# Constant multiplies into a free PSUM bank where TensorE waits, in the first stage and the loop's fill

**Profiler page.** One profiled execution on the slowest core, in us unless ns is written; L12 is line 12 of the kernel. 1 busy time (PEld: TensorE's weight loads), 2 busy tenths in 40 slices (PEclk: granted clock), 3 DMA queues, 4 the chain that ended last, 5 costly groups with the idle time before them and its releaser, 6 DMA issues. The chain is left out here.

```text
span 584.8 us, 15937 instructions
## 1 busy us (share of the span) xinstructions
PE 521.1 (89%) x5940; PEld 389.3 (67%) x5940; DVE 452.9 (77%) x1001; ACT 360.0 (62%) x752; POOL 391.9 (67%) x537
## 2 busy tenths in 40 slices
PE   4893457899999999999999999866999999999985
PEld 2792334677787777777877777652446767767664
DVE  5377544888888888888988888886965788977776
ACT  2104757587787877877878778733485555565540
POOL 3077002387887877878878778864077788888783
PEclk9565777899999999999999999997999999999999
DMA  6800000000000000000000000000462144044011
GB/s 204 316 2 0 3 0 1 1 3 3 3 3 3 3 4 3 2 4 3 3 3 2 4 3 3 3 2 0 92 140 50 50 100 107 19 117 99 28 47 55
DMA packets 11905, 21.73 MB, mean 37 GB/s; under 512 B 4668, under 2 KB 9780, under 8 KB 10164
## 3 DMA queue, kind: packets, MB, share of 16 engines
q1 hardware_dynamic: 11828, 20.71, 13.1%
HBM read 16.24 MB, written 4.33 MB: 35 GB/s over the span
## 5 line engine op out<-in xcount | busy, mean ns | idle before, releaser
L743 POOL TENSOR_TENSOR s_pl<-s_pf,s_ph 128x512 f16<-128x512 f32 x128 | 147.5, 1163 | 48.9 <-ACT s_ph L821 48.9
L907 DVE TENSOR_REDUCE s_mx<-ps 128x4 f32<-128x512 f32 x128 | 83.8, 677 | 30.0 <-PE ps L1050 29.9
L815 ACT ACTIVATE s_pf<-ps 128x512 f32<-128x512 f32 x128 | 76.5, 601 | 23.8 <-PE ps L1063 23.7
L1454 PE MATMUL ps<-s_xt_all,s_w1s 128*128 128x512 f16 x384 | 89.0, 384 | 0.5 <-PEq L726 0.5
L1477 PE MATMUL ps<-s_w2s,s_hid 128*128 128x256 f16 x768 | 88.9, 273 | 0.0
L1477 PEld LDWEIGHTS ps<-s_w2s,s_hid 128*128 128x128 f16 x768 | 75.2, 98 | 11.0
L821 ACT ACTIVATE s_ph<-s_pf 128x512 f16<-128x512 f32 x128 | 77.4, 637 | 0.0
L1095 PE MATMUL ps<-s_zh,s_cth 128*128 128x256 f16 x256 | 69.8, 273 | 0.0
L1095 PE MATMUL ps<-s_zh,s_ctl 128*128 128x256 f16 x256 | 69.8, 273 | 0.0
L1095 PE MATMUL ps<-s_zl,s_cth 128*128 128x256 f16 x256 | 69.8, 273 | 0.0
L1454 PEld LDWEIGHTS ps<-s_xt_all,s_w1s 128*128 128x128 f16 x384 | 37.9, 99 | 41.4 <-issue 3.0
(11 more groups left out here) (219 smaller groups left out, 1246.5 us busy)
## 6 DMA issues: line engine op xcount, KB each, us to landing
s_rep<-picks SPq DMA_DIRECT2D x14, 512.0 KB, 6.3
s_stage<-in_w SPq DMA_DIRECT2D x2, 1024.0 KB, 13.7
out<-s_ot_a SPq DMA_DIRECT2D x16, 128.0 KB, 1.7
out<-s_lg SPq DMA_DIRECT2D x16, 128.0 KB, 1.7
s_stage<-in_wq SPq DMA_DIRECT2D x1, 1024.0 KB, 5.0
s_stage<-in_wk SPq DMA_DIRECT2D x1, 1024.0 KB, 6.7
s_stage<-in_wv SPq DMA_DIRECT2D x1, 1024.0 KB, 8.3
s_stage<-in_wo SPq DMA_DIRECT2D x1, 1024.0 KB, 10.4
```

Source lines behind the costliest of these rows:

```text
L743: nc.gpsimd.tensor_tensor(flat(pl[:, b % 2, 4 * j:4 * j + 4, :]), pf[:, j, :], flat(ph[:, b % 2, 4 * j:4 * j + 4, :]), ALU.subtract).then_ ...
L815: nc.scalar.activation(pf[:, j, :], ST[j % 2][:], ACT.Exp).then_inc(exp_done[j], 1)
L907: nc.vector.tensor_reduce(mx[:, b % 2, c:c + 4], A[ab][:].rearrange("p (h k) -> p h k", h=4), AX.X, ALU.max).then_inc(max_done[hf][ab], 1)
L1454: mm = nc.tensor.matmul(HB[j % NH][:], w1s[:, wp, c, j * P:(j + 1) * P], xt_all[:, GB * g:GB * (g + 1), xp, c, :], start=(k == 0), stop=(k ...
```

**Starting point.**

| what | value |
|---|---|
| median of three runs | 584.06 us (583.51 to 585.05) |
| profiled execution, its own time | 586.67 us |
| its span | 584.8 us |
| mean granted TensorE clock over the span | 0.937 |
| granted clock 40 to 50, 50 to 60, 60 to 70 us | 0.82, 0.50, 0.83 |
| granted clock 70 to 80, 80 to 90, 90 to 100, 100 to 110 us | 0.51, 0.84, 0.79, 0.66 |
| first stage: PE idle ahead of L523, L529 | 2.20 us, 0.78 us |
| first stage: PE idle ahead of the three L575 groups that wait | 2.06, 2.96, 6.64 us |
| fill: PE idle ahead of L1050, four waits on the query rows and maxima | 3.59, 1.38, 4.68, 2.56 us |
| fill: PE idle ahead of L1079 | 1.62 us |
| first VectorE read of a quads bank (L437) and of the last u rows (L447) | 29.03 us, 59.66 us |
| GpSimd's chain of roots | 31.65 to 56.03 us, nearly without a gap |

**Task.**

```python
h = layernorm([emb[x], window3(pca[x]) @ proj_w + proj_b] @ fus_w + fus_b) * g + b   # 28 token ids
y = layernorm(h)
q, k, v = y @ Wq + bq, y @ Wk + bk, y @ Wv + bv          # 16 heads of 64
h = h + layernorm(y + softmax(q @ k.T / 8) @ v @ Wo + bo) * gamma1 + beta1
x = layernorm(h)                                          # then 16 experts, top 2,
h = h + layernorm(x + experts(x)) * gamma2 + beta2        # each takes 64 tokens of a sequence
```

**Change tried.** A multiply of a constant tile is issued 19, 6, 14, 22 and 50 times at five places in the first stage (232 columns, bf16), and 25, 8, 35, 10 and 18 times at five places in the fill (240 columns, f16). Their results are read by nobody. Ahead of the ten in step -2, PE waits for the token rows to be finished, a wait that the work behind it has as well.

```diff
             @block.tensor
             def _(pe):
+                def keep_going(n, out):
+                    for _ in range(n):
+                        nc.tensor.matmul(out, ident16[:], masked[:, 0:8, :].rearrange("p b v -> p (b v)"), start=True, stop=True)
+
+                FREE = 8 * (V + 1)
+
...
+                keep_going(19, psum[0][:, 0:FREE])
                 pe.wait_ge(in_id, 16)
                 pe.wait_ge(tab_step, 8)
...
                 tp.then_inc(mt_ready, 1)
 
+                keep_going(6, psum[0][:, 0:FREE])
                 pe.wait_ge(mt_ok, 1)
...
                 gram()
                 table(2)
+                keep_going(14, psum[5][:, 0:FREE])
                 u_cols(0)
+                keep_going(22, psum[5][:, 0:FREE])
                 u_cols(1)
+                keep_going(50, psum[5][:, 0:FREE])
                 u_cols(2)
...
+                def keep_going(i, place):
+                    n = BETWEEN.get((i, place), 0)
+                    if n and i == -2:
+                        pe.wait_ge(tok_done, B)
+                    bank = CB[1] if i == -2 else ST[0]
+                    for _ in range(n):
+                        nc.tensor.matmul(bank[:, 0:240], gp[:, 0, 0].rearrange("p a u -> p (a u)"), tts[:, 0:240],
+                                         start=True, stop=True)
+
...
+                BETWEEN = {(-4, 0): 25, (-4, 1): 8, (-3, 0): 35, (-2, 0): 18, (-2, 2): 10}
+
                 for i in STEPS:
...
                         q_rows(i + 4, 1)
+                    keep_going(i, 3)
...
                         output(i + 1, 0)
+                    keep_going(i, 2)
                     if has(i + 2):
                         values(i + 2, 0)
+                    keep_going(i, 0)
                     if has(i + 4):
                         score_rows(i + 4, 0)
...
                         output(i + 1, 1)
+                    keep_going(i, 1)
                     if has(i + 4):
                         score_rows(i + 4, 1)
```

**Predicted.** TensorE at half clock was taken to set the pace where the change acts first, ScalarE much of it in the fill. 584 - 8.7 (first stage) - 2 (fill) = 573.4 us, between 570.5 and 579.5.

**Outcome.** Faster: a run takes 1.0% less time than it did.

The kernel with the change takes 577.82 us (median of 4 runs, 577.48 to 578.50), the kernel before beside it 583.78 us (582.65 to 585.05). The ratio is 0.9899, 95% interval 0.9876 to 0.9922: 6.0 us faster, by the medians. Its profiled execution took 577.48 us itself, with a span of 575.7 us.

A forecast was written before the change was run, and what follows sets the result against it.

The forecast's parts named there:

- The multiplies cost nothing there if they run at full clock: First-stage gaps of TensorE: 19 take 1.9 of 2.20 us idle, 6 take 0.6 of 0.78, 50 take 5 of 6.64.
- The tables may not hold the clock: First table: the f32 tables may not hold 2.4 GHz; a fall inside it leaves about 5 us of gain.
- 584 - 8.7: First stage: a gain of 8.7 us, subtracted from a starting time of 584 us.
- GpSimd's chain leaves some 8.5 to 9 us: First stage: chain of roots begins only 5 us earlier, almost gapless for 24 us, leaving some 8.5 to 9 us gain.
- near 10 us that PE gains in the tables: First stage: 3.3 us on each of two tables, about 1.3 on each of two pairs of quads, 1 on products.
- 2 us in the fill: Fill, where ScalarE sets much of the pace: quicker transposes, scores and values save 2 us, part absorbed by VectorE waits.
- the risk that the prediction named for a slower time: Five tightest gaps: clock stays at 1.2 GHz, multiplies take 0.2 us each and overrun; near 590 us; slower: 0.04.

**Why the change brought 6.0 us where 10.7 were predicted.**

**The main cause is the clock of the table products.** Ahead of its tables of 32 f32 instructions, TensorE had stood idle for 2.20 and 0.78 us. The clock was at 1.2 GHz afterwards, and in the execution traced before the change PE worked without a gap for some 19 us from the start of the first table (20.5 to 39.6 us) before it rose. With 19 and 6 multiplies in those two gaps the granted clock was 1.00 from 20 to 30 us instead of 0.50, and the first two tables took 3.76 and 3.79 us instead of 7.07 and 7.09. A kernel with these 25 multiplies alone, and none of the other 182, took 579.86 us against 583.28 (ratio 0.9948, 0.9920 to 0.9975), and its second block began at 61.65 us, as with the whole change (61.76); in four executions of kernels without them it began at 65.92 to 68.89 us.

The Trainium skill, page "TensorE: Matmul & The Clock Gate", section "What's actually happening", puts it so: "the default state is throttled, and activity releases the throttle." The trace agrees for the added multiplies: those ahead of the tables kept the clock up, and behind the 25 of the fill it was up again, as the score rows show (0.40 us instead of 0.61). That PE was busy 10.00 of 10.00 us at a granted 0.50 shows that a PE that is busy in the records need not release it for that long, and there the measurement decides.

**"The multiplies cost nothing there if they run at full clock": right.** The 19 and the 6 ahead of the tables took 2.05 and 0.77 us, and PE still waited 0.32 us for VectorE behind the first group.

**"The tables may not hold the clock": did not happen.** The weak point named was that the clock might fall again inside the first table, although it stood at 2.4 GHz ahead of it. Held once, it stayed there through two tables, the quads and a third table (3.76, 3.79 and 3.79 us).

**"584 - 8.7": the starting point was wrong.** This step took the saving from the trace of one execution and subtracted it from the median. The two traced executions do differ by 9.2 us (586.67 and 577.48): 7.1 up to the second block and 2.1 in the fill. But the one before the change lay 2.9 us above the median of the runs beside the change, the one after it 0.3 below its own, and that leaves 6.0. In the one before the change both first tables were at 1.2 GHz (7.07 and 7.09 us). In another execution of the same, unchanged kernel (583.40 us) the clock rose inside the work and the second table took 3.79 us; its second block began at 65.92 us, 3.0 us sooner. Against that execution the change gains 4.2 us up to the second block (65.92 to 61.76), not 7.1, and 5.9 us of span (581.6 to 575.7). The unchanged kernel ranged from 580.1 to 586.7 us, the changed one from 577.5 to 578.5.

**"GpSimd's chain leaves some 8.5 to 9 us": the right limit, mis-sized.** Of near 10 us that PE gains in the tables, this step let 8.7 through, because GpSimd's chain of roots would begin only 5 us sooner and run as long as before. Between the two traces the first stage gained 7.1 us. The chain began 4.9 us sooner, as forecast, but did not keep its 24.4 us: it took 26.0, and VectorE waited 2.25 us for it ahead of the last u rows. Nearly all of the 1.6 us are small instructions, 0.20 to 0.27 us elsewhere, that ran while VectorE had one with two inputs in SBUF: two took 1.20 and 1.59 us before, three took 1.17, 2.25 and 1.18 us after, 3.9 us above the usual against 2.4. The slowest ends at 46.88 us, with VectorE's at 46.82; beside a reduction of 2.28 us, which has one such input, four kept their 0.20 to 0.27 us in the trace before. The Trainium skill, page "SBUF — State Buffer", section "SBUF: two separate sides", states that VectorE, in an instruction with two SBUF inputs, and a GpSimd instruction that reads SBUF share a port pair that one of them holds to its end while the other blocks; the matching ends agree with it, but no run here took the collision away. The longer chain does not need the change either: in an execution with the fill's groups alone, whose second table was quick by chance, the chain took 26.2 us and VectorE waited 2.24 us; in the second execution of the unchanged kernel it took 24.4 us and the wait was 0.16 us. That the chain took some 2 us from the change is shown: with one power of each group made a subtraction, the wait was gone, the second block began 2.3 us sooner and the changed kernel went from 577.82 to 575.66 us (ratios to the kernel before of 0.9899 and 0.9869), while the kernel before did not move (ratio 0.9998, 0.9971 to 1.0025).

**"2 us in the fill": as forecast between the two traces, not settled by the times.** The step counted 2 us for TensorE's quicker work between ScalarE's. From the first query rows to the first output products behind the fill it is 41.3 us before (68.89 to 110.15) and 39.2 after (61.76 to 100.94). By the medians the fill's five groups brought 1.0 us where the first stage had its five (578.78 to 577.82) and 1.3 us alone (ratio 0.9983, 0.9960 to 1.0006, an interval that includes none). This stretch too differs by chance, 40.0 to 41.5 us in five executions without the groups. Part of the risk that the prediction named for a slower time came true: the clock had fallen again before the fill, the first 25 multiplies took 4.76 us in an idle time that was 3.59 us before the change, and the score rows behind them started 6.35 us after the query rows instead of 4.64. The later groups did what was expected: four transposes took 0.66 instead of 1.12 us.

The parts by medians: 3.4 us for the first two groups, 1.1 for the next three (within the runs' uncertainty, and no row of the first stage shows it), 1.0 for the fill. They make 5.5 us and not 6.0, since the kernel before had a median of 583.28 us beside the runs of the parts and 583.78 beside the change.

**What to carry to other kernels.**

A short idle time of TensorE ahead of a long stretch of work is to be priced by the clock in the stretch behind it; a few multiplies into a free bank can keep it if they end inside the gap at the clock that they will really find. What they buy is then limited by the next engine's chain, and that chain need not keep its length when it starts at another time beside other work (24.4 and 26.0 us here). And where the clock rises by chance, one trace is one draw: set its own time beside the median before subtracting what it shows.

**What was not expected of the hardware.**

A PE that was busy without a gap at 1.2 GHz got its clock back some 19 us after the first table began in one execution, and 9 to 10 us after it in three others (the second table at 3.79, 3.79 and 3.92 us), with the same instructions in the same order. And the column of the granted clock can mislead early in a trace: in one execution it says 1.00 from 20 to 30 us, while a table there took 7.07 us, the duration that it has where the column says 0.50; here the duration was the one to trust.
